# Attention block of a gated cross-attention kernel: first-pair set-up, query spread and last-pair order rearranged

**Trace summary.** The page is one execution under the profiler, slowest core; times in us unless marked ns, Lnnn a source line. Parts: engine busy times, 40 slices in busy tenths (PEclk is TensorE's granted clock), DMA queues, the critical chain, the costliest instruction groups (busy, mean ns, idle before and its releaser), DMA issues.

```text
span 403.8 us, 14568 instructions
## 1 busy us (share of the span) xinstructions
PE 261.2 (65%) x5216; PEld 189.4 (47%) x5216; DVE 326.8 (81%) x897; ACT 219.9 (54%) x921; POOL 196.8 (49%) x324
## 2 busy tenths in 40 slices
PE   1276878888888888888887662605455554401794
PEld 0043545556465555556455442605455554301794
DVE  4547988888898988889788526997888888999595
ACT  3325466555755566555653312676777777777200
POOL 4435776678666786678745420004344444100162
PEclk9999999999999999999999855555878887555999
DMA  6033445534553354444333005900000000000058
GB/s 216 22 116 69 130 125 150 141 88 125 151 147 100 107 154 145 142 107 119 113 101 98 28 27 175 268 2 0 0 1 0 2 0 0 1 0 2 0 156 261
DMA packets 27866, 36.20 MB, mean 90 GB/s; under 512 B 4768, under 2 KB 13216, under 8 KB 27808
## 3 DMA queue, kind: packets, MB, share of 16 engines
q1 hardware_dynamic: 27808, 35.39, 31.0%
HBM read 17.65 MB, written 8.39 MB: 64 GB/s over the span
## 4 chain that ended last, share of the span: by engine, by line
DVE 37%; issue 19%; POOL 17%; ACT 14%; PE 9%; POOLq 1%; DVEq 1%; DMA 1%; ACTq 0%; SPq 0%
DVE m L823 9%; POOL q_bd L1093 7%; DVE negmax L655 6%; DVE o_ps L817 5%; PE s_ps L595 4%; DVE b_ps L817 3%; DVE stats L699 2%; DVE prob L660 2%; POOL z_all L1064 2%; POOL x_res L1104 2%; ACT v_sb L927 2%; ACT prob L893 2%; PE b_ps L541 2%; DVE x L690 2%; DVE o_ps L814 2%
## 5 line engine op out<-in xcount | busy, mean ns | idle before, releaser
L577 PE MATMUL a_ps<-gbd,xr_all 128*128 128x128 f32 x128 | 26.3, 371 | 47.3 <-ACT xn L1034 17.7
L677 DVE STREAM_TRANSPOSE prob_t<-prob 128x1024 f32<-128x1024 f32 x32 | 39.9, 1246 | 17.8 <-ACT prob L893 17.8
L1093 POOL TENSOR_SCALAR q_bd<-z_all,small_sb,consts_sb 128x512 f32<-128x512 f32 x64 | 48.4, 771 | 8.1 <-ACT z_all L940 8.1
L893 ACT ACTIVATE prob<-prob 128x1024 f32<-128x1024 f32 x32 | 33.9, 1059 | 33.6 <-DVE prob L660 33.6
L1064 POOL TENSOR_TENSOR z_all<-o_all,rden 128x512 f32<-128x512 f32 x32 | 34.0, 1061 | 25.7 <-ACT rden L906 25.7
L577 PEld LDWEIGHTS a_ps<-gbd,xr_all 128*128 128x128 f32 x128 | 22.8, 268 | 50.4 <-POOL gbd L1112 45.0
L660 DVE TENSOR_TENSOR prob<-s_ps,negmax 128x1024 f32<-128x1024 f32 x32 | 39.2, 1225 | 5.8 <-DVE negmax L655 5.5
L823 DVE TENSOR_TENSOR m<-m,o_ps 128x80 f32<-128x80 f32 x196 | 37.1, 231 | 8.1 <-ACT o_ps L1017 7.4
L655 DVE TENSOR_REDUCE negmax<-s_ps 128x32 f32<-128x1024 f32 x32 | 38.4, 1199 | 6.4 <-PE s_ps L456 6.4
L474 PE MATMUL o_ps<-v_bd,prob_t 128*32 128x68 f32 x2048 | 37.7, 224 | 4.4 <-issue 2.4
L456 PEld LDWEIGHTS s_ps<-k_bd,q_bd 64*64 64x64 f32 x2048 | 33.5, 137 | 14.0 <-issue 14.0
(11 more groups left out here) (136 smaller groups left out, 679.6 us busy)
## 6 DMA issues: line engine op xcount, KB each, us to landing
v_bd<-v_t SPq DMA_DIRECT2D x64, 72.2 KB, 2.2
x_in<-x SPq DMA_DIRECT2D x16, 256.0 KB, 3.4
ctx_in<-ctx SPq DMA_DIRECT2D x16, 256.0 KB, 3.0
x_res<-x SPq DMA_DIRECT2D x16, 256.0 KB, 3.8
xn_scratch<-xn SPq DMA_DIRECT2D x16, 256.0 KB, 2.6
out<-z_all SPq DMA_DIRECT2D x16, 256.0 KB, 2.7
v_bd<-v_t SPq DMA_DIRECT2D x64, 36.1 KB, 2.2
v_bd<-v_t SPq DMA_DIRECT2D x64, 34.0 KB, 2.2
```

The costliest lines, as they stand in the source:

```text
L577: mm = pe.matmul(a_ps[:, c], row(xr_all, s)[:, c], gbd[s.b][:, t].rearrange("p a i -> p (a i)"), start=True, stop=True)
L677: v.transpose(prob_t[n.b][:].rearrange("p j e h u t -> p (j e h u t)"), prob[n.b][:].rearrange("p a k -> p (a k)")).then_inc(tr, 1)
L893: a.activation(prob[n.b][:], prob[n.b][:], ACT.Exp, scale=SCALE).then_inc(ex, 1)
L1093: ins = pool.tensor_scalar(q_bd[s1.b][:, :, k, :], q_sb[s1.b].rearrange("p (a t) -> p a t", t=TB), small_sb[:, C_BQ:C_BQ + 1], side_mask[: ...
```

**Starting point.**

| what | value |
|---|---|
| median of three runs | 406.25 us (405.34 to 406.26) |
| the profiled execution's own time | 405.59 us |
| its span in the trace | 403.8 us |
| mean granted TensorE clock | 0.864 |
| busy: PE / DVE / ACT / POOL | 65% / 81% / 54% / 49% |
| chain that ended last: DVE / issue / POOL / ACT / PE | 37% / 19% / 17% / 14% / 9% |
| busy DVE, 0 to 8, 8 to 16, 16 to 24, 24 to 32 us | 3.88, 5.49, 1.44, 6.39 us |
| busy DVE, 220 to 230, 230 to 240, 240 to 250 us | 7.16, 2.29, 5.35 us |

**Computes.**

```python
# attention: channels 64 = 8 heads of 8, window of 16 positions
q = Wq @ layernorm(x) + bq;  k = Wk @ ctx + bk;  v = Wv @ ctx + bv       # per batch
k, v = pad(k, 8 left, 7 right), pad(v, 8 left, 7 right)                    # then windows of 16 positions
dots = einsum('bhdt,bhdtw->bhtw', q, k_win) * hd ** -0.5
attn = softmax(dots, axis=-1)
x = x + tanh(g_xattn) * (Wo @ einsum('bhtw,bhdtw->bhdt', attn, v_win) + bo)
# feed-forward on y = layernorm(x), seen as 4 streams of 128 in each row
H_res = (1 - g) * I + g * sinkhorn(logits_res(rmsnorm(y)), 50 iterations)  # g = sigmoid(gate)
H_pre, H_post = softmax(logits_pre), softmax(logits_post)
x = x + tanh(g_ffn) * (H_res @ streams + outer(H_post, (H_pre @ streams) @ W_branch))
```

**Modification.** For the first pair: both `v_bd` buffers are cleared by GpSimd at its start; ScalarE loads the table for exponentials and logarithms first, and takes the three gate values after the first pair's input statistics; the key bias is prepared before the constants' casts; the keys are projected as soon as their input and weights are there, into a bank of `o_ps`, and ScalarE evicts them ahead of values and queries; two of the four masked query copies are made by VectorE, ahead of its transposition of the values, and two by GpSimd. All other pairs keep their order. In the last two steps TensorE does the output projection before the row transposes, and for the last pair the normalisation of the residual moves from GpSimd to VectorE, ahead of the small operations on the deviations of all rows.

```diff
@@ -210,6 +210,9 @@
         l_ps = a_ps[:, 0:NLOG]
         sums_k, lns_k, recs = ([t[:, c * 64:c * 64 + PAIRS * NS].rearrange("p (a n) -> p a n", n=NS)
                                 for t in (o_ps[:, 0], o_ps[:, 1], b_ps[:])] for c in range(3))
+        def keys_ps(s):
+            return o_ps[:, 0] if s.fixed and s.p == 0 else b_ps[:]
+
         m_ps = [s_ps[k // BANKS][:, (k % BANKS) * GT * V:(k % BANKS + 1) * GT * V].rearrange("p a k -> p (a k)")
                 for k in range(NG * BANKS)]
 
@@ -227,6 +230,7 @@
             sem(s) for s in ("q_mm", "k_mm", "v_mm", "q_ev", "q_rdy", "k_ev", "v_ev", "vt"))
         sc, mx, sub, ex, tr, pv, ld, ov, rd, nrm, oc = (
             sem(s) for s in ("sc", "mx", "sub", "ex", "tr", "pv", "ld", "ov", "rd", "nrm", "oc"))
+        q_half = sem("q_half")
         wo, xres, x2_rdy = sem("wo"), sem("xres"), sem("x2_rdy")
         st2_raw, st2, mvc, ln2_a, y2, nw2, xn2_rdy = (
             sem(s) for s in ("st2_raw", "st2", "mvc", "ln2_a", "y2", "nw2", "xn2_rdy"))
@@ -340,6 +344,21 @@
             eng.wait_ge(step, s.p * 4 + 4)
             ready(eng)
             eng.tensor_scalar(dst, src, negmean, t, ALU.add, ALU.mult).then_inc(done, 1)
+
+        def normalise_residual(eng, m):
+
+            eng.wait_ge(y2, m.p + 1)
+            if m.at(-2).exists():
+                eng.wait_ge(xn_st[m.b], (m.uses - 1) * 16)
+                eng.wait_ge(xt_mm, m.p - 1)
+            refine_and_apply(eng, m, mv2[m.b], ln2[m.b], nw2, x2[m.b][:], xn2[m.b][:], xn2_rdy, settle)
+
+        def spread_queries(eng, s, sides):
+
+            for k in sides:
+                ins = eng.tensor_scalar(q_bd[s.b][:, :, k, :], q_sb[s.b].rearrange("p (a t) -> p a t", t=TB),
+                                        small_sb[:, C_BQ:C_BQ + 1], side_mask[:, k:k + 1], ALU.add, ALU.mult)
+            return ins
 
         def normalise_input(eng, s2):
 
@@ -437,6 +456,7 @@
                 def scores(n):
                     s = n.step
                     if n.n == 0:
+                        pe.wait_ge(q_half, 1)
                         pe.wait_ge(const_rdy, 2)
                         pe.wait_ge(zeroed, NZERO)
                         pe.wait_ge(const_ld, 16)
@@ -504,8 +524,10 @@
                     if first.at(-1).exists():
                         values(first.at(-1))
                     if s1.exists():
+                        pe.wait_ge(c_ld[s1.b], s1.uses * 16)
+                        if s1.p == 0:
+                            pe.matmul(keys_ps(s1), w5_sb[:, 1, :], ctx_in[s1.b][:], start=True, stop=True).then_inc(k_mm, 1)
                         pe.wait_ge(xn_rdy, s1.p + 1)
-                        pe.wait_ge(c_ld[s1.b], s1.uses * 16)
                         if m3.exists():
                             pe.wait_ge(l_ev, m3.p + 1)
                         elif s.exists():
@@ -521,13 +543,13 @@
                         pe.matmul(a_ps[hi], w5_sb[hi, 0, hi], xn[s1.b][hi], start=True, stop=True).then_inc(q_mm, 1)
                     if second.exists():
                         scores(second)
-                    if s1.exists():
+                    if s1.exists() and s1.p > 0:
                         pe.wait_ge(v_ev, s1.p + 1)
-                        pe.matmul(b_ps[:], w5_sb[:, 1, :], ctx_in[s1.b][:], start=True, stop=True).then_inc(k_mm, 1)
+                        pe.matmul(keys_ps(s1), w5_sb[:, 1, :], ctx_in[s1.b][:], start=True, stop=True).then_inc(k_mm, 1)
 
                     if second.at(-1).exists():
                         values(second.at(-1))
-                    if m2.exists():
+                    if m2.exists() and s.p < PAIRS:
                         rows_transposed(m2, s1)
                     if m1.exists():
                         pe.wait_ge(oc, (m1.p + 1) * NG)
@@ -543,6 +565,8 @@
                                                    o_c[m1.b].rearrange("p g (e b u t) -> p b u (g e) t", b=2, u=U, t=TB)[:, b, u],
                                                    start=(u == 0), stop=(u == U - 1), skip_group_check=True)
                         mm.then_inc(wo, 1)
+                    if s.p >= PAIRS:
+                        rows_transposed(m2, s1)
                     if second.at(1).exists():
                         scores(second.at(1))
                     if m2.exists():
@@ -631,6 +655,9 @@
                 def clear():
 
                     v.wait_ge(const_ld, 16)
+                    v.wait_ge(small_ld, 16)
+                    v.tensor_tensor(bk_head[:], head_mask, small_sb[:, C_BK:C_BK + 1].broadcast_to([P, V]),
+                                    ALU.mult).then_inc(gain_rdy, 1)
                     v.tensor_copy(ident_bf[:], ident).then_inc(const_rdy, 1)
                     v.tensor_copy(mask_bf[:], consts_sb[:, K_MASK:K_MASK + KW]).then_inc(const_rdy, 1)
 
@@ -642,12 +669,8 @@
                     v.tensor_tensor(gains[:, 4:5], gains[:, 7:8], gains[:, 1:2], ALU.mult).then_inc(vec_g, 1)
                     v.wait_ge(vec_g, 3)
                     v.tensor_tensor(gains[:, 5:6], gains[:, 1:2], gains[:, 4:5], ALU.subtract).then_inc(gain_rdy, 1)
-                    v.wait_ge(small_ld, 16)
                     v.tensor_tensor(gains[:, 3:4], gains[:, 0:1], small_sb[:, C_BO:C_BO + 1],
                                     ALU.mult).then_inc(gain_rdy, 1)
-                    v.tensor_tensor(bk_head[:], head_mask, small_sb[:, C_BK:C_BK + 1].broadcast_to([P, V]),
-                                    ALU.mult).then_inc(gain_rdy, 1)
-                    v.memset(v_bd[1][:], 0.0).then_inc(cleared, 1)
 
                 def softmax_shift(n):
 
@@ -702,6 +725,9 @@
                         v.bn_aggr(mv2[m2.b][:], stats2[:]).then_inc(st2, 1)
                     if first.exists():
                         turn(first)
+                    if s1.fixed and s1.p == 0:
+                        v.wait_ge(q_ev, 1)
+                        spread_queries(v, s1, (0, 1)).then_inc(q_half, 1)
                     if s1.exists():
                         v.wait_ge(v_ev, s1.p + 1)
                         if m1.exists():
@@ -731,6 +757,7 @@
                     if second.at(-1).exists():
                         turn_output(second.at(-1))
                     if s.fixed and s.p == PAIRS + 1:
+                        normalise_residual(v, m2)
                         deviations()
 
                 n = [0]
@@ -880,11 +907,15 @@
 
             @block.scalar
             def _(a):
-                a.wait_ge(small_ld, 16)
-                a.activation(gains[:, 0:1], small_sb[:, C_GX:C_GX + 1], ACT.Tanh).then_inc(act_g, 1)
-                a.activation(gains[:, 1:2], small_sb[:, C_GF:C_GF + 1], ACT.Tanh).then_inc(act_g, 1)
                 a.preload_act_table_set("natural_log_exp_and_others")
-                a.activation(gains[:, 2:3], small_sb[:, C_GATE:C_GATE + 1], ACT.Exp, scale=-1.0).then_inc(act_g, 1)
+
+                def gates_of_small():
+
+                    a.wait_ge(small_ld, 16)
+                    a.activation(gains[:, 2:3], small_sb[:, C_GATE:C_GATE + 1], ACT.Exp, scale=-1.0).then_inc(act_g, 1)
+                    a.activation(gains[:, 0:1], small_sb[:, C_GX:C_GX + 1], ACT.Tanh).then_inc(act_g, 1)
+                    a.activation(gains[:, 1:2], small_sb[:, C_GF:C_GF + 1], ACT.Tanh).then_inc(act_g, 1)
+                    a.preload_act_table_set("natural_log_exp_and_others")
 
                 def exponentials(n):
 
@@ -905,6 +936,15 @@
                     settle(a)
                     a.activation(rden[m.b][:], rden[m.b][:], ACT.Exp, scale=-1.0).then_inc(rd, 1)
 
+                def keys(s1):
+
+                    a.wait_ge(k_mm, s1.p + 1)
+                    settle(a)
+                    for h in range(V):
+                        ins = a.activation(k_bd[s1.b][:, h, PAD:PAD + T], keys_ps(s1), ACT.Identity,
+                                           scale=head_mask[:, h:h + 1], bias=bk_head[:, h:h + 1])
+                    ins.then_inc(k_ev, 1)
+
                 def inverse_deviation(m, st, mv, ln, done, y):
                     a.activation(ln[m.b][:, 0:1], mv[m.b][:, 1:2], ACT.Ln, bias=LN_EPS).then_inc(done, 1)
                     a.wait_ge(done, m.p + 1)
@@ -915,6 +955,10 @@
                     s3, s1, m2 = s.at(3), s.at(1), s.at(-2)
                     first, second = Group(s, 0), Group(s, 1)
 
+                    if s1.fixed and s1.p == 0:
+                        a.wait_ge(gain_rdy, 1)
+                        a.wait_ge(const_ld, 16)
+                        keys(s1)
                     if first.at(-1).exists():
                         outputs(first.at(-1))
                     if first.exists():
@@ -938,16 +982,8 @@
                             a.wait_ge(q_rdy, s1.p - 1)
                         settle(a)
                         a.copy(q_sb[s1.b], a_ps[:]).then_inc(q_ev, 1)
-                    if s1.exists():
-                        if s1.fixed and s1.p == 0:
-                            a.wait_ge(gain_rdy, 3)
-                            a.wait_ge(const_ld, 16)
```

(27 more changed lines are left out.)

**Estimate beforehand.** Chains at both ends of the attention, not engine throughput, were taken as the bound. Start 6.4 us, less 0.8 for value transfers, plus 1.4 at the end gave 7.0; with 0.3 allowed for disturbance, 399.5 us, range 397.8 to 402.2.

**Outcome.** New time over old: 0.9819, so faster.

The changed kernel took 398.81 us (median of 4 runs, 398.27 to 399.18), the kernel before 405.79 us (median of 4 runs beside it, 404.87 to 406.26). The ratio is 0.9819 with a 95% interval of 0.9802 to 0.9837. The span in the trace went from 403.8 to 396.5 us.

What follows compares the result with a forecast made beforehand.

Steps and rivals of the forecast that it cites:

- the two ends of the attention: Start and end of the attention: both act on chains, not engine throughput; 6.4 us gained at the start, 1.4 at the end.
- The clear of the second value buffer moved off VectorE: Start: without VectorE's 3.91 us clear the second pair's statistics come about 3.9 us earlier; ScalarE goes on near 9.6 us.
- such a hold: Start: GpSimd's longer clears delay VectorE's first normalisation, late value transfers then set the pace: about 408 us; slower, chance 0.03.
- The shared query spread: First pair: half of GpSimd's 3.02 us query spread goes to VectorE, 1.5 us gained; spread ends near 14.1 us.
- Keys projected first: First pair: key eviction ahead of the queries loses 1.45 us; GpSimd's normalisation out of the spread's way gains about 1.5 us.
- The value transfers: First pairs: transfers start only about 2 us earlier, take over 7 us to issue, second pair's products wait: 0.8 us off.
- The last two steps: End: projection about 2.6 us earlier, of which 0.75 us remains, plus 0.65 us from VectorE's normalisation: 1.4 us.

**Why the total was right and both halves of it were not.**

**The direction and the main cause.** The prediction took the two ends of the attention for chains whose time reaches the end of the kernel, and this held. The changed kernel took 398.81 us against 405.79 us. The largest single cause is that the second value buffer is no longer cleared by VectorE ahead of the second pair's statistics: with this clear alone put back the kernel took 402.05 us, by the ratios 2.9 us more. In the trace the first scores start 4.3 us earlier (16.46 against 20.80 us), and of that 4.07 us are still there at the residual of pair 14, near 223 us; the last two steps add 3.0 us; the Sinkhorn iterations and the output behind them last as long as before (156.1 and 156.3 us). With the last two steps as before and only the start changed, the kernel took 401.45 us beside 405.7 us, a ratio of 0.9892 (0.9868 to 0.9917), against 0.9819 (0.9802 to 0.9837) for the whole change: the two parts are about 4 and 3 us. The prediction had 5.3 us (6.4 less 0.8 and 0.3) and 1.4 us. The total, 399.5 us, was near by luck: one half was too large, since GpSimd's clear held VectorE, and the other too small, since TensorE's clock was higher than before, by similar amounts.

**The clear of the second value buffer moved off VectorE: the largest part of the start, over-sized.** The prediction let ScalarE go on near 9.6 us, 3.9 us earlier for the clear and about 1 us for the rest, and the spread of the queries end near 14.1 us. Measured were 10.93 us and 16.20 us: 1.3 us of the difference stand ahead of ScalarE, 0.3 us between the query copy and GpSimd's spread, and 0.46 us in the spread itself (1.96 us against half of 3.02 us). With the clear alone put back on VectorE the first row maximum came 2.96 us later and the kernel took 402.05 us beside 406.36 us. Two terms were missing. VectorE stood 0.91 us before its clear, which the move also saves. And GpSimd, which now clears until 8.57 us, holds the first normalisation: this operation of 128x512 began at 6.39 us and took 2.46 us instead of 0.55 us, ending just behind the clear. The statistics came 3.59 us earlier, which is about 3.91 + 0.91 us of the clear, 0.67 us of an earlier first normalisation, less the 1.91 us of the hold. The prediction mentioned such a hold only as the way to a slower kernel and allowed 0.3 us for it. When the second clear of GpSimd was held back behind that normalisation, the normalisation took 0.55 us, but the casts of 128x128 and 128x32 behind it took 3.89 and 3.77 us, the second waiting behind the first, and ended with the clear, and the kernel was 2.4 us slower than the changed one; with the clear behind the casts too, none of the three was held, the statistics started 1.42 us earlier and ScalarE went on at 9.51 us, near the 9.6 us of the forecast. So the hold is shown, and by that run it is 1.4 us on the statistics, but only 0.5 us on the first scores, as GpSimd's own clear then ends later and delays its part. The Trainium skill, "SBUF — State Buffer", section "Who interferes with whom", says that VectorE and GpSimd share one pair of ports, and that copies, casts and `tensor_scalar` of VectorE in a two-port mode block fully against a GpSimd instruction that started first; these traces agree: 2.46 us for the normalisation and 3.89 us for the first cast, each ending within 0.3 us of the clear, while statistics (0.69 us) and operations of one or two columns ran beside a clear without loss.

**The shared query spread: right in kind, with the same effect the other way round.** Forecast was 1.5 us for giving half of the 3.02 us to VectorE. With all four copies on GpSimd the first row maximum came 1.05 us later (399.39 us beside 405.7 us); the intervals of the times overlap, and in the trace 0.58 us of it are left at the residual of pair 14, so what it is worth at the end is not resolved. The difference at the start: VectorE's two copies took 1.00 us, and GpSimd's two, starting 0.26 us behind them, took 1.96 us; they took 1.52 us in the run in which VectorE had finished before.

**Keys projected first: no gain.** The prediction booked 1.45 us of loss for the key eviction standing ahead of the queries, and a gain of the same size for GpSimd's normalisation no longer being in the way. With the keys in their old order the first row maximum came 0.49 us earlier, the residual of pair 14 0.90 us earlier, and the time was the same within its interval (ratio 0.9816 against 0.9819). The queries were ready 1.4 us earlier there, but GpSimd normalises the second pair until 14.0 to 14.2 us in either case, and the late keys were ready (15.83 us) at nearly the moment at which GpSimd's copies were (15.71 us).

**The value transfers: no loss where 0.8 us were forecast.** The prediction read that the second pair's value products already wait for transfers, and took off 0.8 us because the transfers start only about 2 us earlier. They start 0.83 us earlier (15.73 against 16.56 us), and the first pair's value products do wait for them, TensorE for 0.46 us. Yet VectorE's row maxima keep their distances: the first is 4.34 us earlier than before and the 30th of 32 is 4.37 us earlier. The pause of 0.76 us that was read as the second pair's wait is also there ahead of the first pair's products in the kernel before, where no transfer ends it. The 0.3 us that are lost between the first row maximum and the residual of pair 14 are lost behind the 30th maximum, so not to the transfers of the first pairs; their cause was not tested. In eight traces with the same code in this part it lasts 203.1 to 203.6 us.

**The last two steps: right at half clock, and the clock gave nearly as much again.** The prediction let the projection start about 2.6 us earlier; it let the copy of the logits of pair 14, which come behind it now, hold ScalarE so that 0.75 us remained of that, and gave VectorE's normalisation 0.65 us. Its mis-sized step is that it took the half clock of the profile before for granted. Counted from VectorE's last transposition of outputs to the first operation on all logits, the traces show:

| last two steps | TensorE's clock while it works there | to the last residual | to the first operation on all logits |
|---|---|---|---|
| kernel before | half | 7.29 us | 16.69 us |
| new order of TensorE, normalisation on GpSimd | half | 4.64 us | 15.74 us |
| new order, normalisation on VectorE, GpSimd's second clear held back until the first normalisation | half | 4.64 us | 15.01 us |
| changed kernel | full until soon after 228 us, half, full from 232 to 235 us, half | 4.04 us | 13.58 us |

So at half clock the order brings 2.65 us on the residual and 0.95 us at the end of the steps, and VectorE's normalisation 0.73 us: 1.68 us where the forecast was 1.4 us. The remaining 1.43 us are the clock: the projection took 3.09 us instead of 3.68 us and the eight products of the logits 1.07 us instead of 1.90 us. The two together are 3.1 us; 0.1 us is lost ahead of the transposition, which leaves the 3.0 us. The order alone does not set the clock: with the same order of TensorE the logits took 1.07 us in four traces (the changed kernel, keys in the old order, all copies on GpSimd, clear back on VectorE) and 1.90 or 1.91 us in three (normalisation back on GpSimd, the clear held back until the normalisation, and until the casts). So the clock's part of the end's gain comes and goes. The Trainium skill, "TensorE: Matmul & The Clock Gate", Part 1, says that the clock is at half by default and that activity releases it. The trace of the changed kernel agrees: the clock falls to half in the first microsecond of the projection, behind a pause of 3.17 us, is full again by 232 us, as the row transposes behind the projection end, and falls in the next pause, of 2.65 us; in the kernel before it falls in the pause of 4.76 us before the row transposes and everything up to the logits runs at half clock. The three other traces show no release: with GpSimd's clear held back until the normalisation TensorE ran projection and transposes from 228.52 to 233.25 us, and the logits behind them were still at half clock.

**What stays open.** The reordered table loads and gates of ScalarE were not tried alone; in the trace VectorE's first normalisation chain starts 0.67 us earlier (5.31 against 5.98 us). What the clear, the spread and the keys account for (2.96 + 1.05 - 0.49 us) leaves about 0.8 us of the 4.3 us at the first scores. The stretch of 0.91 us before VectorE's clear appears in two traces, of the kernel before and of the one with that clear put back; its cause was not tested. What makes the clock rise in four traces of the last two steps and not in three is open too.

**What to carry to other kernels.**

Work moved to an idle GpSimd is not free for VectorE: look in the timeline for wide copies, casts and `tensor_scalar` of VectorE in its stretch, and place the long GpSimd operation where none stands, or it only changes which operation is held. When several parts of a change meet at one join, ask of each whether another input of that join is ready earlier; here the keys were not the late one. A sum that comes out right says little about its terms; a trace landmark close behind each part (here the first row maximum, the last residual and the first operation on all logits) shows each of them where the times cannot tell them apart. A landmark far behind an edit carries more than the edit: with the same code, the stretch from the first row maximum to the residual of pair 14 differed by up to 0.5 us between traces, and the one behind the logits by up to 2 us. Before a gain is put down to an order, compare stretches at the same granted clock.

**What was not expected of the hardware.**

- During a GpSimd clear of 3.95 us, a VectorE cast of 128x128 that takes 0.22 us alone took 3.89 us, but VectorE's statistics over 512 columns took 0.69 us both beside a clear and without one.
- GpSimd clears 128x4624 as fast as VectorE (3.95 and 3.91 us).
- The granted TensorE clock in the last two steps was not the same in traces of kernels with the same order of TensorE there: the eight products of the logits took 1.07 or 1.90 us.
